# A two-layer-type graph network on one core: in the first layer ScalarE instead of VectorE builds the one-hots of the gathered rows

## The chip, the cores and the metric

One core of a Trainium2 chip runs the whole program in one launch. The metric is the device time in microseconds (us). TensorE (PE in the profile; its weight loads are PEld), VectorE (DVE), ScalarE (ACT), GpSimd (POOL) and SyncE (SP, which here issues DMAs) each run an instruction stream of their own and meet at semaphores.

## The reference, cut to what matters

```python
h = relu(layernorm(x))                      # x: 6250 nodes x 128
for i in range(3):                          # first network: three mean-aggregating layers
    xp  = relu(h @ lin_w[i].T + lin_b[i])
    agg = segment_sum(xp[src], dst, n) / cnt        # 106250 edges, sorted by dst
    h   = agg @ linl_w[i].T + linl_b[i] + h @ linr_w[i].T
    if i != 2: h = layernorm(relu(h), ln_g[i], ln_b[i])
x = x + h
h = relu(layernorm(x))                      # second network: one message passing layer with edge features
m = relu(concat(h[src], h[dst], edge_attr) @ msg_w1 + msg_b1) @ msg_w2 + msg_b2
agg = segment_sum(m, dst, n) / max(cnt, 1)
out = x + relu(concat(h, agg) @ upd_w1 + upd_b1) @ upd_w2 + upd_b2
```

The change touches only the `segment_sum(xp[src], dst)` of layer i = 0.

## The kernel before, in words

The 6272 padded nodes are 49 tiles of 128. Each of the three layers goes over the destination nodes in 17 steps; step 0 covers 128 nodes and each of steps 1 to 16 covers 384. Of these 384, the sum for 256 nodes comes from a dense adjacency block (`ring`, 49 tiles x 256 columns, bf16) multiplied with the node table in three bf16 parts (`tab`, 9 matmuls per pair index, line 679). The other 128 nodes take the gathered route: GpSimd gathers the rows of their edges from DRAM into `rows3` (seen as `own` in the profile, line 610), 17 chunks of 128 edges per step in six groups of up to three, and PE multiplies each chunk with a one-hot matrix `hotg` (seen as `onehot`) that says which of the 128 nodes an edge belongs to.

In layer 0 the adjacency blocks do not exist yet. Step s sums with block s while block s+1 is built, 16 "pairs" of 16 columns each. For pair i:

- DVE `make_hot(i)` writes three 128x392 one-hots and a small one (lines 1416, 1418) and three wider ones (`make_lo`, line 1404), for some pairs one or two further chunks (lines 1438 to 1442). It runs at most four pairs ahead of PE. At i = 0, 4, 8, 12 it first reads chunk bounds from SBUF into registers (`pairs.load`, line 406, a TENSOR_LOAD on the engine's queue).
- PE `make_pair(i)` multiplies them into `ps_x` or `ps_b`, in turn, and then does nine matmuls of the running sum.
- ACT `keep_pair(i)` copies the 128x800 result to `ring` (line 1094) and `place_pair` prepares three numbers for a pair eight later (line 1084). PE can start pair i+2 only when pair i was copied out.

When ACT has copied pair 15, SP stores the finished block to DRAM (`adj_dram<-ring`, line 523, 3136 KB).

Between the pairs stands the tail of the step before. ACT `collect` (after its pair 2, line 1105) and `keep_root` (after its pair 3, line 1110) copy out what PE's `project` (after PE's pair 3) needs and makes; DVE `measure` (after DVE's pair 5, lines 1515 to 1535) takes `projected` and `root_kept`; ACT `spread` (pair 5, line 1114, a Sqrt), DVE `normalise` (pair 7), PE `flip` (pair 7), ACT `features` (pair 8), PE `feed` (pair 10), ACT `first_part` (pair 11) and DVE `split_parts` (at the step's end, lines 1561 to 1566) follow.

The six groups of gathered rows: DVE `make_near(j)` makes the one-hots of group j after its pairs 2, 4, 6, 9, 11, 13, one instruction per chunk (line 1460: is the column number equal to the edge's place?). Ahead of the first group it reads the window's bounds into registers (`near.load`, line 443, also a TENSOR_LOAD) and computes the places `relw` (line 1455). PE `sum_near(j)` uses them after its pairs 4, 6, 8, 11, 13, 15. `hotg` has 12 slots, so four groups are alive at a time; `near_used` counts the groups that PE has finished. In steps 1 to 15 of layer 0 all of this lies between the pairs; in step 16 and in layers 1 and 2 no block is built.

Of the kernel before, what the change touches and what calls it, by code (L numbers as in the profile page):

```python
# [8 lines left out]
P = 128  # L9
# [32 lines left out]
GP = 17  # L42
# [24 lines left out]
def gnn_kernel(nc, x, src_c, dst_c, dst_g, dst_r, edge_t, consts, codes, bases, pair_bases, mats, rows, cols, out):  # L67
    ctx = ExitStack()
    with ctx:
# [81 lines left out]
        relw = sb("relw", [P, 2, GP])  # L151
        idxg = sb("idxg", [P, 2, GP], I32)
# [78 lines left out]
        idx_made, near_made, near_hot, near_used = (sem(n) for n in ("idx_made", "near_made", "near_hot", "near_used"))  # L231
        more_in, more_idx, more_rel, more_hot, more_used = (
# [57 lines left out]
        class Step:  # L290
            def __init__(self, g, like, with_prev=True):
# [13 lines left out]
                self.makes = like + 1 < NBK  # L305

# [36 lines left out]
        HOT_AT = (2, 4, 6, 9, 11, 13)  # L343
# [316 lines left out]
        def _(pe):  # L660
# [130 lines left out]
            def sum_near(s, j):  # L791

                pe.wait_ge(near_hot, s.group(j) + 1)
                pe.wait_ge(s.rows_sem(j), s.rows_value(j))
                for i in chunks(j):
                    last = sum_rows(s, rows3[:, s.slot(i), :], hotg[:, s.slot(i), :])
                last.then_inc(near_used, 1)
# [242 lines left out]
        def _(act):  # L1040
# [56 lines left out]

            def collect(s):

                n = s.w + s.w // P if s.layer == 0 else s.w  # L1100
                act.wait_ge(summed_up, s.g + 1)
                act.wait_ge(projected, s.g + LEAD)
                if s.layer == 0:
                    act.wait_ge(rc_made, s.g + 1)
                nc.scalar.activation(total[:, 0:n], sums[s.par][:, 0:n], ACT.Copy).then_inc(averaged, 1)
# [32 lines left out]
            def steps_of(s):  # L1138
                after = {2: collect, 3: keep_root, 5: spread, 8: features, 11: first_part}
                if s.makes:  # L1140
                    n = s.then()
                    for i in range(PB):
                        keep_pair(n, i, (n.g - n.par) * 8 if s.like else None)
                        if i < PH:
                            place_pair(n, i + PH)
                        else:
                            place_pair(n.then(), i - PH)
                        if s.prev and i in after:
                            after[i](s.prev)
# [76 lines left out]
        def _(dve):  # L1226
# [37 lines left out]
            dve.memset(least[:, :, :], float(NT))  # L1264
            dve.memset(eps[:, :], EPS).then_inc(ready, 1)
# [184 lines left out]

            def make_near(s, j):

                if j == 0:
                    near.load(s)
                    dve.tensor_scalar(relw[:, s.odd, :], dst_f[:, bass.ds(near.first(), GP)],
# [128 lines left out]
            def steps_of(s):  # L1584
                after = {5: measure, 7: normalise}
                if s.makes:
# [6 lines left out]
                    for i in range(PB if s.like else 0):  # L1593
                        make_hot(s.then(), i)
                        if s.near and i in HOT_AT:
                            make_near(s, HOT_AT.index(i))
# [173 lines left out]
```

## Time and profile before

| | |
|---|---|
| three runs, us | 2783.02, 2784.12 (median), 2787.86 |
| profiled execution, us | 2783.33 |
| its span, us (first to last instruction) | 2781.5 |
| first `relw` of layer 0 with a block to build, last such | 183.7, 765.4 |
| PE, DVE, ACT busy over the span | 82%, 52%, 19% |

The profiled execution is 1.8 us longer than its span. The layer that the change touches lies between about 180 and 800 us; the busy shares over the whole span say little about it.

### The profile page before, as it was taken

How to read it: one execution, taken by the hardware profiler on the slowest of the kernel's cores; microseconds unless marked ns; L12 is line 12 of the kernel's file. 1: busy time of each engine (PE TensorE's matmuls, PEld its weight loads, DVE VectorE, ACT ScalarE, POOL GpSimd, SP SyncE). 2: the span in 40 equal slices, each digit the busy share in tenths (PEclk: the TensorE clock that was granted, in tenths of full speed). 3: DMA queues.
4: the chain of work that ended last, by engine and by line, in shares of the span. 5: the costliest groups of instructions: out<-in, count | busy, mean ns of one | idle time of the engine just before them, and what ended most of it. 6: DMA issues, size and time to landing. Idle time of an engine off the chain costs nothing.

```text
span 2781.5 us, 71683 instructions
## 1 busy us (share of the span) xinstructions
PE 2288.5 (82%) x21578; PEld 1980.1 (71%) x21579; DVE 1437.2 (52%) x4965; ACT 534.9 (19%) x961; POOL 1696.8 (61%) x1810
## 2 busy tenths in 40 slices
PE   2488888888887899997999996887887777888786
PEld 2356666666676788886888885776777776877775
DVE  8588888888852333322333333444454444444443
ACT  1244444444420001100111111011111111101110
POOL 2024544544435777765777765777777777777774
PEclk8799999999999999998999997999989999899888
DMA  4334434434455776666776666555554554555453
GB/s 128 94 104 152 139 123 150 148 113 153 138 161 197 241 240 221 239 188 214 252 241 226 236 224 213 157 158 148 164 163 151 166 165 152 171 157 170 149 165 83
DMA packets 253824, 476.52 MB, mean 171 GB/s; under 512 B 126845, under 2 KB 191755, under 8 KB 247146
## 3 DMA queue, kind: packets, MB, share of 16 engines
q1 hardware_dynamic: 172506, 325.70, 34.1%
q0 software_dynamic: 68400, 142.83, 18.5%
q10 hardware_dynamic: 12768, 6.42, 0.8%
q14 instruction: 109, 0.89, 0.1%
q8 instruction: 41, 0.67, 0.1%
HBM read 384.85 MB, written 89.95 MB: 171 GB/s over the span
## 4 chain that ended last, share of the span: by engine, by line
PE 24%; issue 19%; POOL 19%; DVE 16%; DMA 14%; DVEq 6%; ACT 1%; POOLq 1%; SPq 1%; ACTq 0%
POOL rows_g L654 11%; PE ps_h L679 10%; POOL own L610 7%; DMA own<-parts_dram,idxg 6%; DMA rows_g<-table,idx 4%; DVE own L1416 3%; DVE own L1404 3%; DMA idx<-src_c 3%; PE ps_h L952 2%; PE ps_b L980 2%; PE ps_t L679 2%; PE ps_x L980 2%; DVEq L406 1%; DVE onehot L1460 1%; PE ps_x L679 1%
## 5 line engine op out<-in xcount | busy, mean ns | idle before, releaser
L610 POOL DMA_INDIRECT own<-parts_dram,idxg x816 | 791.2, 970 | 561.9 <-PE ps_h L679 302.3
L654 POOL DMA_INDIRECT rows_g<-table,idx x832 | 809.4, 973 | 265.9 <-issue 247.5
L679 PE MATMUL ps_h<-ring,tab 128*128 128x256 bf16 (+2 forms) x7497 | 923.2, 273 | 3.7 <-issue 1.5
L679 PEld LDWEIGHTS ps_h<-ring,tab 128*128 128x128 bf16 (+1 forms) x7497 | 716.6, 99 | 129.6 <-issue 14.0
L952 PE MATMUL ps_h<-onehot,tab 128*128 x2432 | 324.5, 295 | 72.2 <-issue 54.5
L952 PEld LDWEIGHTS ps_h<-onehot,tab 128*128 128x128 f32 x2432 | 305.9, 207 | 78.8 <-issue 77.6
L1179 ACT ACTIVATE tab<-rows_g 128x1024 f32<-128x1024 f32 x104 | 110.0, 1057 | 955.7 <-DVE rows_g L1665 939.5
L679 PE MATMUL ps_h<-onehot,own 128*128 128x128 bf16 x2448 | 191.8, 221 | 77.5 <-DMA own<-parts_dram,idxg 70.4
L1416 DVE TENSOR_SCALAR own<-iota,rows_g 128x392 bf16<-128x392 f16 x792 | 215.5, 327 | 58.0 <-issue 29.4
L679 PEld LDWEIGHTS ps_h<-onehot,own 128*128 128x128 bf16 x2448 | 162.3, 98 | 88.1 <-issue 45.0
L1640 DVE SCALAR_TENSOR_TENSOR onehot<-ps_t,con,dst_f 128x1024 f32 x152 | 194.2, 1278 | 9.5 <-issue 8.9
L980 PE MATMUL ps_b<-tab 128*128 x1848 | 136.5, 237 | 68.6 <-DVE tab L1656 67.6
L980 PEld LDWEIGHTS ps_b<-tab 128*128 x1848 | 125.0, 106 | 77.3 <-issue 74.0
L679 PE MATMUL ps_x<-own 128*128 128x400 bf16 x528 | 119.4, 343 | 66.4 <-DVE own L1404 57.0
L1404 DVE TENSOR_SCALAR own<-iota,onehot 128x128 bf16<-128x128 f16 (+1 forms) x792 | 171.4, 280 | 0.0
L980 PE MATMUL ps_x<-tab 128*128 x1800 | 128.3, 226 | 39.7 <-DVE tab L1656 35.8
L1460 DVE TENSOR_SCALAR onehot<-iota,relw 128x128 bf16<-128x128 f16 x816 | 154.3, 269 | 9.4 <-PE ps_h L679 2.5
L679 PE MATMUL ps_t<-mat,small 128*128 128x128 f32 x980 | 157.7, 295 | 0.6 <-ACT small L1124 0.6
L1665 DVE TENSOR_TENSOR rows_g<-ps_x,rows_g 128x1024 f32<-128x1024 f32 x52 | 63.7, 1225 | 175.3 <-DMA rows_g<-table,idx 159.6
L980 PEld LDWEIGHTS ps_x<-tab 128*128 x1800 | 113.4, 101 | 53.3 <-issue 48.4
L1094 ACT ACTIVATE ring<-ps_x 128x800 bf16<-128x800 f32 x132 | 110.4, 837 | 189.9 <-PE ps_x L679 189.8
L679 PEld LDWEIGHTS ps_t<-mat,small 128*128 128x128 f32 x980 | 141.0, 197 | 5.6 <-ACT small L1124 1.0
(199 smaller groups left out, 2397.8 us busy)
## 6 DMA issues: line engine op xcount, KB each, us to landing
ring<-adj_dram SPq DMA_DIRECT2D x32, 3136.0 KB
tab<-edge_t SPq DMA_DIRECT2D x104, 512.0 KB
tab<-dst_g SPq DMA_DIRECT2D x104, 512.0 KB
adj_dram<-ring SPq DMA_DIRECT2D x16, 3136.0 KB, 11.0
rows_g<-table,idx POOLq DMA_INDIRECT x832
own<-parts_dram,idxg POOLq DMA_INDIRECT x816
small<-xt_dram SPq DMA_DIRECT2D x48, 192.0 KB, 4.0
parts_dram<-tab SPq DMA_DIRECT2D x96, 96.0 KB
```

What stands on the lines that cost most here:

```text
L610: pool.indirect_dma_start(rows3[:, s.slot(i), :], None, parts_dram[s.layer % 2], bass.IndirectOffsetOnAxis(ap=idxg[:, s.odd, i:i + 1], axi ...
L654: pool.indirect_dma_start(rows_g[:, s, k, :], None, table, bass.IndirectOffsetOnAxis(ap=idx[:, s, k:k + 1], axis=0),).then_inc(gathered[s] ...
L679: return nc.tensor.matmul(at, lhs, rhs, start=start, stop=stop, skip_group_check=True)
L952: last = nc.tensor.matmul(ps_a[:, bass.ds(v % 2, 1), 0:P], rows_of(k), hs[:, :, k, :], start=(k == 0), stop=(k == K - 1))
L980: last = nc.tensor.matmul(acc[:, k * P:(k + 1) * P], onehot_t[:, bass.ds(q % 2, 1), k * P:(k + 1) * P], q_parts[:, part, bass.ds(n * P, P) ...
L1094: nc.scalar.activation(ring[:, par, :, i * 2 * TW:(i + 1) * 2 * TW].rearrange("p s (k t) -> p s k t", k=2), got.rearrange("p k (s t) -> p ...
L1179: nc.scalar.activation(msg[s % 2], rows_g[:, s, :, :].rearrange("p k f -> p (k f)"), ACT.Relu) \
L1404: return dve.tensor_scalar(to, iota[:, shift:shift + to.shape[-1]], place_of, None, ALU.is_equal)
L1416: dve.tensor_scalar(mov[:, r, k, 0:CODES], iota[:, :], code[:, bass.ds(first + k, 1)], None, ALU.is_equal)
L1460: last = dve.tensor_scalar(hotg[:, s.slot(i), :], iota[:, 0:P], relw[:, s.odd, i:i + 1], None, ALU.is_equal)
L1640: dve.scalar_tensor_tensor(onehot[:, bass.ds(v % 2, 1), :, :].rearrange("p s k n -> p (s k) n"), ps_iota.rearrange("p (a n) -> p a n", a=1 ...
L1665: dve.tensor_tensor(r, ps_m[s % 2][:, :], r, ALU.add).then_inc(m_sum, 1)
```

## The change

In steps 1 to 15 of layer 0, DVE no longer runs `make_near`. `place_near` at the step's start (ahead of pair 0) reads the bounds and computes the places with the sign turned. ACT then makes the one-hots of each group in two passes: `apart_near` after its pairs 0, 2, 4, 6, 9, 11 writes |column - place| per chunk (Abs, bias = the negated place) into a new buffer `apart` that holds one group, and `light_near` after its pairs 1, 3, 5, 7, 10, 12 writes Relu(1 - that) over the whole group into `hotg`. PE waits for `near_lit` instead of `near_hot` there. Step 16 of layer 0 and the other layers keep `make_near` on DVE.

```diff
+        one = sb("one", [P, 1])
+        apart = flat[:, 3 * NCOL + 3 * MORE:3 * NCOL + 3 * MORE + GJ * P // 2].bitcast(BF16)
...
+                self.lit = self.near and self.makes
...
-        HOT_AT = (2, 4, 6, 9, 11, 13)
+        APART_AT = (0, 2, 4, 6, 9, 11)
+        LIT_AT = (1, 3, 5, 7, 10, 12)
...
             def sum_near(s, j):
-                pe.wait_ge(near_hot, s.group(j) + 1)
+                if s.lit:
+                    pe.wait_ge(near_lit, s.group(j) + 1)
+                else:
+                    pe.wait_ge(near_hot, s.group(j) - ((NBK - 2) * GN - 1))
...
+            def apart_near(s, j):
+                if j == 0:
+                    act.wait_ge(near_made, s.window + 1)
+                if not isinstance(s.window, int) or s.group(j) > 0:
+                    act.wait_ge(near_lit, s.group(j))
+                for k, i in enumerate(chunks(j)):
+                    last = nc.scalar.activation(apart[:, k * P:(k + 1) * P], iota[:, 0:P], ACT.Abs,
+                                                bias=relw[:, s.odd, i:i + 1])
+                last.then_inc(near_apart, 1)
+            def light_near(s, j):
+                n = len(chunks(j))
+                act.wait_ge(near_apart, s.group(j) + 1)
+                act.wait_ge(near_used, s.group(j) + 1)
+                at = s.slot(j * GJ)
+                nc.scalar.activation(hotg[:, at:at + n, :].rearrange("p s n -> p (s n)"), apart[:, 0:n * P], ACT.Relu,
+                                     bias=one[:, 0:1], scale=-1.0).then_inc(near_lit, 1)
...
                         else:
                             place_pair(n.then(), i - PH)
+                        if s.lit and i in LIT_AT:
+                            light_near(s, LIT_AT.index(i))
+                        if s.lit and i in APART_AT:
+                            apart_near(s, APART_AT.index(i))
                         if s.prev and i in after:
                             after[i](s.prev)
...
+            def place_near(s):
+                near.load(s)
+                if not isinstance(s.window, int) or s.window >= 2:
+                    dve.wait_ge(near_apart, (s.window - 1) * GN)
+                dve.tensor_scalar(relw[:, s.odd, :], dst_f[:, bass.ds(near.first(), GP)],
+                                  con[:, bass.ds(s.tile + C_BASE, 1)], -1.0, ALU.subtract, ALU.mult) \
+                    .then_inc(near_made, 1)
...
                     for i in range(PB if s.like else 0):
+                        if s.lit and i == 0:
+                            place_near(s)
                         make_hot(s.then(), i)
-                        if s.near and i in HOT_AT:
-                            make_near(s, HOT_AT.index(i))
                         if s.prev and i in after:
                             after[i](s.prev)
```

Where this puts the instructions is seen in the order of the built programs. On DVE before, in the loop over the steps of layer 0, this stands behind pair 2 (branches left out): the bounds, the places and the first group's one-hots, then pair 3.

```order
L443 TENSOR_LOAD gspan
L446 ISA
L1455 ISA
L1455 TENSOR_SCALAR relw<-dst_f,con 128x17
...
L1460 TENSOR_SCALAR onehot<-iota,relw 128x128 x3
...
L1416 TENSOR_SCALAR own<-iota,rows_g 128x392
```

On DVE in the change, the same place of the loop has only the pairs, and the bounds and places stand at the loop's start, ahead of the read of pair 0's bounds (line numbers are those of the changed kernel: 448 is `near.load`, 1489 the places, 411 `pairs.load`, 1449 the first one-hot of pair 0).

```order
L448 TENSOR_LOAD gspan
L1488 REGISTER_ALU
L451 ISA [waits near_apart]
L1489 ISA
L1489 TENSOR_SCALAR relw<-dst_f,con 128x17
L411 ISA
L411 REGISTER_ALU
L411 TENSOR_LOAD rows_g
L1446 ISA
L417 ISA [waits built]
L1449 TENSOR_SCALAR own<-iota,rows_g 128x392
```

So the register read of the window moved from behind pair 2 to the step's start, and 17 one-hot instructions per step are gone from DVE.

On ACT before, a step of the loop begins like this: pairs 0 to 2, `collect` (line 1105), pair 3, `keep_root` (line 1110); register instructions are left out.

```order
L1094 ACTIVATE ring<-ps_x 128x50x16 [waits built]
...
L406 TENSOR_LOAD rows_g
...
L1084 ACTIVATE onehot<-rows_g 128x3
...
L1105 ACTIVATE small<-ps_h 128x387 [waits rc_made,projected,summed_up]
...
L1110 ACTIVATE small<-ps_t 128x384 [waits measured,root_made]
```

On ACT in the change the same stretch reads as follows (1102 is `keep_pair`, 1113 Abs, 1123 Relu, 1133 `collect`, 1138 `keep_root`).

```order
L1102 ACTIVATE ring<-ps_x 128x50x16 [waits built]
...
L1113 ACTIVATE rows_g<-iota,relw 128x128 [waits near_lit]
L1113 ACTIVATE rows_g<-iota,relw 128x128 x2
...
L1123 ACTIVATE onehot<-rows_g,one 128x384 [waits near_used,near_apart]
...
L1113 ACTIVATE rows_g<-iota,relw 128x128 x2
L1133 ACTIVATE small<-ps_h 128x387 [waits rc_made,projected,summed_up]
...
L1123 ACTIVATE onehot<-rows_g,one 128x384 [waits near_used,near_apart]
L1138 ACTIVATE small<-ps_t 128x384 [waits measured,root_made]
```

Six Abs and two Relu now stand ahead of `keep_root`, three Abs directly ahead of `collect`. The built program of the change has one ACT_TABLE_LOAD on ACT, at the program's start, as the one before has.

## Rows read from the trace of the kernel before

**Rows 1.** Busy time by stretch: ten steps of layer 0, one period, and 3.8 us after.

```profile
core 0: us, PE busy (x) PEld busy (x) DVE busy (x) ACT busy (x) POOL busy (x), PEclk, DMA share, GB/s
280.00:700.00 420.00, 366.81 (x3256) 281.55 (x3257) 354.55 (x1766) 192.08 (x379) 191.22 (x207) 0.98 0.42 138
402.67:443.72 41.05, 35.39 (x318) 27.12 (x318) 35.08 (x177) 18.78 (x37) 19.55 (x21) 1.00 0.43 142
443.72:447.50 3.78, 3.78 (x27) 2.87 (x28) 3.69 (x20) 1.02 (x2) 0.00 (x0) 0.64 0.10 28
```

**Rows 2.** The chain that ended last, 280 to 700 us, by line.

```profile
by line: issue 23.2%; DVE own L1416 14.7%; DVE own L1404 14.1%; DVEq L406 4.8%; DVE onehot L1460 4.6%; DVE own L1418 4.0%; DVEq L1429 3.5%; DVEq L443 2.8%; PE ps_h L679 2.7%; DVE onehot L1438 2.4%; DVE onehot L1440 1.9%; DVE relx L1442 1.5%
```

**Rows 3.** Line 1455, 180 to 790 us: durations, first and last start.

```profile
L1455 DVE TENSOR_SCALAR relw<-dst_f,con x15: 234/235/236, 183.7 to 765.4; 128x17 f32 x15
```

**Rows 4.** Timeline of PE, 402 to 445 us: start, us, [idle before <-releaser].

```profile
402.67 0.85 PE L679 MATMUL ps_x<-own 128*128 128x400 bf16 x4 [1.41 <-DVE own L1404]
...
426.55 0.85 PE L679 MATMUL ps_x<-own 128*128 128x400 bf16 x4 [1.63 <-DVE own L1404]
...
432.96 0.85 PE L679 MATMUL ps_b<-own 128*128 128x400 bf16 x4 [0.93 <-DVE own L1404]
...
437.17 0.51 PE L679 MATMUL ps_x<-onehot 128*128 128x400 bf16 x2 [0.20 <-DVE onehot L1404]
...
443.72 0.85 PE L679 MATMUL ps_x<-own 128*128 128x400 bf16 x4 [2.64 <-DVE own L1404]
```

**Rows 5.** Timeline of DVE, 402 to 440 us.

```profile
402.48 0.57 DVE L1460 TENSOR_SCALAR onehot<-iota,relw 128x128 bf16<-128x128 f16 x3
402.96 0.78 DVE L1416 TENSOR_SCALAR own<-iota,rows_g 128x392 bf16<-128x392 f16 x3
...
439.62 0.87 DVE L1522 SCALAR_TENSOR_TENSOR small<-ps_t,rc,small 128x128 f32<-128x128 f32 x3
```

**Rows 6.** Register reads by line, stretch (L443: 200-780, 780-1640; L406: 420-422.5, 422.5-425).

```profile
L443 DVEq TENSOR_LOAD <-gspan x14: 1799/1889/2018, 223.1 to 763.1; - x14
L443 DVEq TENSOR_LOAD <-gspan x32: 528/539/784, 797.5 to 1623.1; - x32
L406 DVEq TENSOR_LOAD <-rows_g x1: 614/614/614, 421.8 to 421.8; - x1
L406 PEldq TENSOR_LOAD <-rows_g x1: 1610/1610/1610, 424.7 to 424.7; - x1
```

**Rows 7.** SP's issue of the block store at 424 us, and DMA landing (280 to 700).

```profile
423.96 0.36 SPq L523 DMA_DIRECT2D adj_dram<-ring  x1
...
adj_dram<-ring SPq DMA_DIRECT2D x10, 3136.0 KB, 11.0
```

**Rows 8.** ACT's groups, 280 to 700 us: count | busy us, mean ns | idle before.

```profile
L1084 ACT ACTIVATE onehot<-rows_g 128x3 f32 x164 | 47.5, 290 | 15.4 <-issue 13.8
L1121 ACT ACTIVATE small<-ps_t,col 128x384 f32<-128x384 f32 x11 | 7.2, 653 | 0.0
L1105 ACT ACTIVATE small<-ps_h 128x387 f32<-128x387 f32 x10 | 4.8, 484 | 0.0
```

**Rows 9.** Timeline of ACT, 401 to 436 us.

```profile
401.05 0.29 ACT L1084 ACTIVATE onehot<-rows_g 128x3 f32 x1
401.24 0.28 ACT L1114 ACTIVATE std<-mv,eps 128x3 f32<-128x3 f32 x1
...
427.43 0.84 ACT L1094 ACTIVATE ring<-ps_x 128x800 bf16<-128x800 f32 x1 [3.67 <-PE ps_x L679]
...
431.09 0.84 ACT L1094 ACTIVATE ring<-ps_x 128x800 bf16<-128x800 f32 x1 [0.35 <-PE ps_x L679]
...
433.85 0.84 ACT L1094 ACTIVATE ring<-ps_b 128x800 bf16<-128x800 f32 x1 [1.36 <-PE ps_b L679]
...
435.78 0.49 ACT L1110 ACTIVATE small<-ps_t 128x384 f32<-128x384 f32 x1 [0.91 <-PE ps_t L679]
```

**Rows 10.** Line 1052, the whole span: the table load.

```profile
L1052 ACT ACT_TABLE_LOAD  x1: 1283/1283/1283, 15.5 to 15.5; - x1
```

More of the change, by code:

```diff
@@ L231, in gnn_kernel @@
         idx_made, near_made, near_hot, near_used = (sem(n) for n in ("idx_made", "near_made", "near_hot", "near_used"))
+        near_apart, near_lit = sem("near_apart"), sem("near_lit")
         more_in, more_idx, more_rel, more_hot, more_used = (
@@ L1264, in _ @@
             dve.memset(least[:, :, :], float(NT))
+            dve.memset(one[:, :], 1.0)
             dve.memset(eps[:, :], EPS).then_inc(ready, 1)
@@ L1454, in make_near @@
                     near.load(s)
+                    if s.like == NBK - 1:
+                        dve.wait_ge(near_apart, (NBK - 2) * GN)
                     dve.tensor_scalar(relw[:, s.odd, :], dst_f[:, bass.ds(near.first(), GP)],
```

## Prediction

> **What bounds the kernel now.** I first read the busy times of a stretch inside layer 0. From 280 to 700 us PE is busy 367 of 420 us, DVE 355 and ACT 192 [rows 1], so either PE or DVE could set the pace and ACT stands idle more than half of the time. The chain that ended last decides between the two: it runs almost wholly through DVE's lines and DVE's queue, with only 2.7% on the largest PE line [rows 2]. The gathered rows' one-hots (L1460) have 4.6% of it, the window's register read (DVEq L443) 2.8%, not counting the "issue" share around them.
>
> The period of a step follows from the line that computes the places: 15 starts from 183.7 to 765.4 us [rows 3], 14 periods, 41.55 us each. I work in one of them, from PE's pair 6 at 402.67 to PE's pair 6 at 443.72, 41.05 us [rows 1]. Within it PE waits four times: 1.63 us before pair 0, then 0.93, 0.20 and 2.64 us [rows 4]. The last three are true waits for DVE, 3.77 us. The first, which the view puts down to DVE, I take as PE's own: its register read at 424.7 took 1.61 us [rows 6]. So PE alone would need about 41.05 - 3.77 = 37.3 us.
>
> That register read shows a second thing. The window's read on DVE takes 1.80 to 2.02 us in 14 steps of layer 0, but 0.54 us in the 32 later ones [rows 6]; DVE's read at 421.8 took 0.61 [rows 6]. The slow ones stand where the block store is under way: SP issues it at 423.96, 3136 KB, landing 11.0 us later [rows 7], while the window's read comes behind DVE's pair 2. A read ahead of the store is quick, one during it slow; that the store is the cause is argued from the times only.
>
> **DVE's part of the change.** Three one-hots delay the next instruction from 402.48 to 402.96, 0.48 us [rows 5], 0.16 each; 17 are 2.75 us per step. The places (0.235 us, [rows 3]) stay. The window's read goes from behind pair 2 to the step's start, where DVE's read was quick: 1.89 - 0.54 = 1.35 us less [rows 6]. Bounds: nothing less if the slowness came with the instruction and not the place; and the read of pair 0's bounds now stands 0.8 us later (0.54 + 0.24), so that it may become slow itself, up to 1.3 us back. I take 1.35 because all quick rows are away from the store. DVE by itself then needs 41.05 - 4.1 = 36.95 us.
>
> **ACT's part.** Abs and this Relu do not occur in the trace's layer 0 at these sizes. The nearest rows: a bias-carrying ACTIVATE over three columns takes 290 ns, a copy of 387 columns 484, and one of 384 with scale and bias from memory 653 [rows 8]; 800 columns take 0.84 us [rows 9]. The slope between 387 and 800 columns is 0.86 ns a column, so that Abs over 128 is 290 + 108 = 398 ns and Relu over 384 is 618 ns. Two neighbours start 0.19 us apart though the first lasts 0.29 [rows 9], so 0.10 us of each is overlapped: 0.30 and 0.52 in sequence. A step adds 17 x 0.30 + 5 x 0.52 + 0.41 (two chunks) = 8.1 us to ACT's 18.8 [rows 1], 26.9 of some 38: room overall.
>
> The Trainium skill ("ScalarE: Activation LUTs", Rules for kernel authors) speaks against such a move: elementwise Relu, add and the like belong on VectorE, which it calls up to about three times as fast in bf16. Our rows give that ratio, 1.42 us on ACT against 0.48 for a group. If the engines' work were simply added up, the rule would make a step 5.3 us longer and the time some 2863 us, on the side of the slower rival below. The trace does not bear out that reading, as ACT idles; what is left of it is the place of the work, which comes next.
>
> **Where ACT's work lies on the path.** DVE's `measure` needs `root_kept`, which ACT gives at 435.78 + 0.49 = 436.27, and which in turn lies behind ACT's pairs 0 to 3. From the copy of pair 0 at 427.43 to 436.27 ACT idles 0.35 + 1.36 + 0.91 = 2.62 us [rows 9] and works 6.22. In the change two groups of Abs and two Relu come into this stretch: 6 x 0.30 + 2 x 0.52 = 2.84 us. If ACT then has no gap, `root_kept` comes at 427.43 + 6.22 + 2.84 = 436.5. DVE started the step that needs it at 439.62 [rows 5]; by its own savings it would be there at 439.62 - 4.1 = 435.5, so it waits 1.0 us. What follows up to PE's pair 6 (the rest of `measure`, pair 6 on DVE) is unchanged, so that the period is 3.1 us shorter: 37.95, longer than PE's 37.3 and DVE's 36.95. This chain is the new bound.
>
> Bounds for ACT's price: from below Abs 0.19 (the three-column spacing) and Relu 0.38 (the 484 ns copy less the overlap), 1.9 us, `root_kept` at 435.55, and PE's own 37.3 decides, 3.77 us saved; from above Abs 0.48 (the 387-column row without overlap) and Relu 0.65, 4.2 us, `root_kept` at 437.85, 1.8 us saved. I take the middle, as the slope fits rows of the same engine.
>
> **Other edits at nothing.** PE's new wait costs nothing as long as ACT is under three pairs late: group j is lit after ACT's pair 1, 3, 5, 7, 10, 12 and used after PE's pair 4, 6, 8, 11, 13, 15; if that cover went, PE would wait with the pairs behind it. `light_near` waits for slots that PE freed four groups ago. The Abs wait for ACT's own earlier Relu, a pair back. Step 16 and layers 1 and 2 are as before.
>
> **Sum.** 3.1 us in this period; I take 3.0 for the mean step, since pair 0's bounds are read nearer to the store: 15 x 3.0 = 45. From the profiled execution, 2783.3 - 45 = 2738.3; the median of the three runs is 0.8 above that execution, so 2739. Changes under 0.2%, 5.6 us, can't be told from none.
>
> **Rivals.**
> - *The forecast*, ACT's chain to `measure` sets the pace: 1.8 to 3.6 us a step, 2729 to 2757. Chance 0.57.
> - *ACT's work is wholly hidden*, because Abs is cheaper or the places in the two steps of the loop lie better: 3.77 us by PE, up to 4.1 by DVE. After the 2.64 us wait the granted clock fell to a mean of 0.64 for 3.8 us [rows 1], the lower of the two levels for a part of it; shorter waits would give such stretches back to PE. 2722 to 2727. Chance 0.17.
> - *Late copies take a good part of it.* PE may start pair i+2 only after ACT has copied pair i, and twelve of sixteen pairs now carry Abs or Relu behind their copy. If each of the twelve holds PE by 0.2 us, 2.4 us go and 0.7 stay: 2773; with 0.1 us, 2755. For it: three Abs and `collect` in one pair add 1.4 us, where ACT's gaps in the rows are 0.35 to 1.36. Against it: two PSUM buffers let ACT lag a whole pair. Chance 0.18.
> - *Slower.* The same chain with dear passes: from 2.84 us upward every further us in ACT's pairs 0 to 3 delays `root_kept` by one. At 6.0 us (twice my price) `measure` starts when it does now, and nothing is won; at 8 us, 1.0 for each of the eight instructions, the step is 2.0 longer and the time 2783 + 30 = 2813. Against it: no ACT row of up to 387 columns is over 0.65. Chance 0.03, and 0.03 for within 0.2%.
> - *Function tables change places in each step.* A table load takes 1.28 us and stands once, at the start, in the trace [rows 10]; the changed program has one as well. Were Abs in another set than Sqrt, two loads around the Sqrt of each step, 2.57 us, would lie on ACT, at most 39 us in all if nothing hid them, and eat the gain: 2777. Chance 0.02, half of it slower.
>
> The Trainium skill ("ScalarE: Activation LUTs", Table sets: the hidden batching unit) has cheap functions such as Relu and Abs in every set, so that none is switched for; the single load agrees.
>
> **How the numbers follow.** Faster: 0.57 + 0.17 + 0.18, less 0.01 for the third's slow end, and no share of the table case: 0.91. Same 0.05, slower 0.04. The range takes in DVE's and PE's own bounds at the low end, with 3 us for the clock (2719), and at the high end the late copies up to 1.2 us a step left (2766). That leaves out about 0.15.
>
> **What would show it.** Right: the period of the places' line falls to about 38.5 us; DVE's register read of the window takes about 0.55 us in layer 0; Abs 0.40 and Relu 0.62 us; ACT's busy time grows by some 120 us to 155, DVE's falls by 40; DVE waits about 1 us at L1522's counterpart for ACT; PE's waits before pair 6 shrink to about 1 us. Wrong: a slow window read at the step's start; PE waiting for `ring` copies on ACT at many pairs, or for `near_lit`; Abs of over 0.5 us.

## The result and the profile after

The changed kernel takes 2762.46 us (median of 4 runs, 2759.33 to 2767.29), the kernel before 2785.99 (4 runs, 2783.02 to 2789.58) beside it: a ratio of 0.9917, 95% interval 0.9900 to 0.9934. It is 23.5 us faster, where 45 were forecast. The sign and the range held; the likeliest case, in size and in mechanism, did not. The profiled execution of the changed kernel took 2763.45 us, its span is 2761.7.

The page of the changed kernel, its part 1:

```profile
PE 2292.0 (83%) x21578; PEld 1984.7 (72%) x21579; DVE 1393.9 (50%) x4711; ACT 646.4 (23%) x1306; POOL 1685.6 (61%) x1810
```

ACT's busy time grew from 534.9 to 646.4 us and DVE's fell from 1437.2 to 1393.9: the work moved as the diff says. The rows that answer to [rows 3, 6, 8, 10], from the changed kernel's groups by line (lines 1489 and 448 up to the end of layer 0, lines 1113 to 1138 from 280 to 700 us; for ACT: count | busy us, mean ns | idle before):

```profile
L1489 DVE TENSOR_SCALAR relw<-dst_f,con x15: 234/235/456, 179.6 to 745.9; 128x17 f32 x15
L448 DVEq TENSOR_LOAD <-gspan x15: 533/547/656, 178.9 to 745.0; - x15
L1113 ACT ACTIVATE rows_g<-iota,relw 128x128 bf16<-128x128 f16 x180 | 58.7, 388 | 0.0
L1123 ACT ACTIVATE onehot<-rows_g,one 128x384 bf16<-128x384 bf16 x64 | 37.5, 585 | 0.0
L1138 ACT ACTIVATE small<-ps_t 128x384 f32<-128x384 f32 x10 | 4.9, 486 | 0.3 <-PE ps_t L684 0.2
L1060 ACT ACT_TABLE_LOAD x1 | 1.3, 1283 | 15.3 <-DVE tab L1317 15.3
```

Abs is 0.388 us (0.398 forecast); Relu is 0.602 in the median over both widths (0.618 forecast for 384 columns); one table load stands as before. The window's read takes 0.53 to 0.66 us in all of layer 0, where it took 1.89. Yet the period of the places is (745.9 - 179.6) / 14 = 40.45 us, not the 38.5 forecast. Everything that was priced came out as priced, and half of the gain is missing.

DVE's timeline in the changed kernel shows where. The first piece is at the loop's return to its head (it comes every second step, since the loop's body is two steps), the second at the step that follows without a return:

```profile
380.85 0.56 DVE L1610 TENSOR_TENSOR tab<-small,tab 128x384 f32 x1
385.30 0.40 DVE L1489 TENSOR_SCALAR relw<-dst_f,con 128x17 f32 x1 [3.89 <-issue]
387.79 0.78 DVE L1449 TENSOR_SCALAR own<-iota,rows_g 128x392 bf16<-128x392 f16 x3 [2.09 <-issue]
...
421.65 0.56 DVE L1610 TENSOR_TENSOR tab<-small,tab 128x384 f32 x1
423.34 0.23 DVE L1489 TENSOR_SCALAR relw<-dst_f,con 128x17 f32 x1 [1.13 <-issue]
424.41 0.78 DVE L1449 TENSOR_SCALAR own<-iota,rows_g 128x392 bf16<-128x392 f16 x3 [0.84 <-PE ps_b L684]
```

At the return 6.38 us pass from the last split operation (its end, 381.41) to the first one-hot of pair 0; in the kernel before it was 1.97. Without a return it is 2.20 us, before 0.95. PE pays for it: its timeline has the wait ahead of pair 0, the only one over 0.5 us between 380 and 425 us.

```profile
389.32 1.51 PE L684 MATMUL ps_x<-own 128*128 128x400 bf16 x4 [6.02 <-DVE own L1437]
390.63 2.13 PE L684 MATMUL ps_h<-ring,tab 128*128 128x256 bf16 x9
...
394.69 0.84 PE L684 MATMUL ps_x<-own 128*128 128x400 bf16 x4
395.37 1.15 PE L684 MATMUL ps_h<-ring,tab 128*128 128x256 bf16 x9
```

It pays a second time: behind the wait the same matmuls take 1.51 and 2.13 us where they take 0.84 and 1.15 a few pairs later. The granted clock stood at the lower of its two levels (1.2 GHz) there. Over the first 7 us from pair 0 it was 0.70 to 0.81 in eight of eleven steps between 268 and 673 us and 1.00 in the other three; in the kernel before it was 0.76 in two of eleven and 1.00 in nine.

The chain of waits takes the return apart (start us, us, what). First the changed kernel:

```profile
381.69 0.07 DVEq L362
381.76 2.28 issue
384.04 0.04 DVEq L362
...
384.25 0.66 DVEq L448
...
385.30 0.14 DVE relw L1489
385.47 0.04 DVEq L411
385.54 1.98 DVEq L411
```

Then the kernel before, at the same return:

```profile
381.91 0.08 DVEq L357
381.99 0.50 issue
382.57 0.10 DVEq L357
382.71 0.07 DVEq L406
382.81 0.81 DVEq L406
```

Two things are dearer. The loop's jump leaves 2.28 us with nothing on the engine where it left 0.50; it is so in every return of the changed kernel (2.24 to 2.56, against 0.47 to 0.50). And pair 0's read of its bounds takes 1.98 us where it took 0.81: it now falls into the block store, which SP issues at 384.24. Behind the reads the changed kernel's list of DVE's waits from 280 to 690 us (us in total, times, longest) has this:

```profile
DVE relw L1489 <- issue: 25.0, 10, 4.0
DVE own L1449 <- issue: 23.6, 22, 2.1
DVE own L1449 <- PE ps_x L684: 6.5, 5, 2.4
DVE small L1566 <- PE ps_t L684: 6.4, 5, 1.6
DVE own L1449 <- PE ps_b L684: 3.5, 3, 1.7
DVE small L1566 <- ACT small L1138: 2.2, 2, 1.4
...
DVE degree L1559 <- ACT small L1133: 1.2, 2, 0.7
```

The same list of the kernel before:

```profile
DVE relw L1455 <- issue: 19.0, 10, 2.1
DVE own L1416 <- issue: 16.7, 15, 2.2
DVE own L1416 <- PE ps_b L679: 13.6, 10, 2.0
DVE own L1416 <- PE ps_x L679: 2.0, 1, 2.0
```

The sum of the rows on `relw` and `own` is called the **reads' idle time** below: DVE's idle time ahead of the places and the pairs, where the register reads, the jump and waits for free slots lie. It is 51.3 us before and 58.6 after in this stretch.

Laid over DVE's queue records, this idle time splits by what the queue was doing (us a step, before and after): the window's read 1.63 and 0.55, the pairs' reads 2.24 and 2.66, the jump 0.24 and 1.12, all else 1.05 and 1.35. So the window's read did become cheap, and the jump is the largest of the items that grew.

### The profile page after: what moved, and what is told of

The parts are those of the page before. It is cut to its first block, busy times and chain, and to the rows that moved or that the text cites. A ratio compares the mean times of both kernels' runs of the same rounds, so it can differ in the third digit from the quotient of the medians.

```text
span 2761.7 us, 71891 instructions
## 1 busy us (share of the span) xinstructions
PE 2292.0 (83%) x21578; PEld 1984.7 (72%) x21579; DVE 1393.9 (50%) x4711; ACT 646.4 (23%) x1306; POOL 1685.6 (61%) x1810
## 4 chain that ended last, share of the span: by engine, by line
PE 29%; issue 17%; POOL 17%; DMA 16%; DVE 13%; DVEq 4%; ACT 1%; SPq 1%; ACTq 0%; POOLq 0%
PE ps_h L684 14%; POOL rows_g L659 12%; DMA own<-parts_dram,idxg 8%; POOL own L615 5%; DMA rows_g<-table,idx 4%; DMA idx<-src_c 3%; DVE own L1437 2%; PE ps_t L684 2%; DVE own L1449 2%; PE ps_b L988 2%; PE ps_x L988 2%; PE ps_x L684 2%; PE ps_h L960 1%; DVEq L411 1%; PE ps_b L684 1%
## 5 line engine op out<-in xcount | busy, mean ns | idle before, releaser
L1437 DVE TENSOR_SCALAR own<-iota,onehot 128x128 bf16<-128x128 f16 (+1 forms) x792 | 165.4, 269 | 0.0
L1709 DVE TENSOR_TENSOR rows_g<-ps_b,rows_g 128x1024 f32<-128x1024 f32 x52 | 63.7, 1224 | 164.5 <-DMA rows_g<-table,idx 133.7
L1566 DVE SCALAR_TENSOR_TENSOR small<-ps_t,rc,small 128x128 f32<-128x128 f32 x147 | 42.8, 345 | 201.0 <-PE ps_t L684 194.4
```

Source lines behind the costliest of these rows:

```text
L1437: return dve.tensor_scalar(to, iota[:, shift:shift + to.shape[-1]], place_of, None, ALU.is_equal)
L1566: last = dve.scalar_tensor_tensor(z[:, c], ps_proj[:, c], rc[:, bass.ds(s.tile + h, 1)], root[:, c], ALU.mult, ALU.add)
L1709: dve.tensor_tensor(r, ps_m[s % 2][:, :], r, ALU.add).then_inc(m_sum, 1)
```

## The experiments

Theory S: the gain is lost at DVE's step start, to the jump and to the reads. Theory C: it is lost on ACT, whose passes hold up `collect`, `keep_root` or the copies. Each ran beside the kernel before on its chip: e1, e2, e3 and e5 on one, e4, e7, e8 and e9 on a second, e6, e10, e11 and e12 on a third, e13 and e14 together. "Step" is the mean of 13 steps of layer 0 in the profiled execution, from one start of DVE's last split operation to the last (before: 260.77 to 796.78; after: 263.53 to 780.97); "reads" is the reads' idle time from 280 to 690 us, divided by 410 and multiplied by the step.

| kernel | median us | ratio, interval | step us | reads us/step |
|---|---|---|---|---|
| before | 2785.99 | | 41.23 | 5.16 |
| after | 2762.46 | 0.9917, 0.9900-0.9934 | 39.80 | 5.69 |
| e1_early | 2758.65 | 0.9914, 0.9898-0.9931 | 39.16 | 5.86 |
| e2_pad128 | 2768.69 | 0.9946, 0.9926-0.9967 | 40.23 | 5.92 |
| e3_unroll | 2742.52 | 0.9854, 0.9837-0.9872 | 38.12 | 2.79 |
| e5_tail_first | 2762.23 | 0.9923, 0.9906-0.9940 | 39.73 | 5.83 |
| e4_noabs | 2765.48 | 0.9932, 0.9909-0.9955 | 39.78 | 6.04 |
| e7_pad56 | 2755.61 | 0.9894, 0.9872-0.9917 | 39.18 | 5.27 |
| e8_before_unroll | 2751.90 | 0.9886, 0.9862-0.9911 | 38.77 | 3.09 |
| e9_before_pad60 | 2797.89 | 1.0043, 1.0026-1.0059 | 41.81 | 5.79 |
| e6_before_head | 2771.92 | 0.9966, 0.9950-0.9982 | 40.31 | 4.50 |
| e10_unroll_tail | 2742.54 | 0.9865, 0.9844-0.9886 | 37.94 | 2.59 |
| e11_unroll_noabs | 2739.30 | 0.9845, 0.9825-0.9864 | 37.95 | 2.82 |
| e12_unroll_early | 2739.76 | 0.9846, 0.9822-0.9869 | 37.99 | 2.80 |
| e13_after_sliver | one run, other work | | 38.48 | 4.66 |
| e14_before_sliver | one run, other work | | 38.86 | 2.90 |

**e1_early: the places a step earlier.**

```diff
-                        if s.lit and i == 0:
-                            place_near(s)
...
+                if s.layer == 0 and s.makes and s.then().lit:
+                    place_near(s.then())
                 if s.prev:
                     split_parts(s.prev)
```

(Its first and last window are made as the loop's borders ask.) 

> The change, with the places of the next step made at the end of the step (behind the one extra chunk, ahead of the split of the parts) and not at its start; step 16 of the layer uses the places with turned sign. Theory S (the gain was lost at the step's start on DVE: there the return to the loop's head waits 2.28 us for code in place of 0.50, and the read of pair 0's bounds takes 1.98 us in place of 0.81 since it now falls into the block store, in every second step): the return still waits 2.2 us, but pair 0's read stands 0.8 us earlier and takes under 1.0 us, so 6 x 1.2 = 7 us less, 2755 us. Theory C (the gain was lost on ACT, whose passes lie ahead of the copies that measure needs): no change, 2762 within 4 us.

2758.65 us, 3.8 less than after. Pair 0's read came ahead of the store and fell to 0.62 us, but the jump still cost 2.28 (2.25 to 2.50 in six returns), and the reads' idle time did not shrink: later pairs' reads met the store instead. By the ratios (0.9914 and 0.9917) it can't be told from no help, and the jump is the part that stays.

**e2_pad128: the loop moved in the code.**

```diff
+            with dve.If(0 < pairs.is_over()):
+                for _ in range(128):
+                    dve.reg_mov(leftover, 0)
             run_steps(dve, steps_of)
```

> The change, with 128 register moves on DVE ahead of the loops over the steps, in a branch that is not taken, so that only the place of the loop in DVE's code shifts. Theory S, if the wait at the return to the loop's head hangs on where the loop lies in the code: the 2.28 us become another value, 0.5 at best, and the time follows with 6 x 1.8 to 6 x 3.0 us, 2745 to 2752; if it hangs on something else, the 2.28 us stay and so does the time, 2762. Theory C: 2762 whatever the wait does, as ACT sets the pace.

2768.69 us, and the jump at 2.23 to 2.57. The compiled program holds none of the register moves, so that the loop moved by two instructions only, and its ratio's interval overlaps with after's. It tells nothing for or against the code's place; e7 repeats it with instructions that stay.

**e3_unroll: DVE's loop written out.** Steps 2 to 15 of layer 0 stand one behind the other on DVE; the other engines keep their loop.

```diff
+                if l == 0 and eng is nc.vector:
+                    for g in range(a, b):
+                        do(Step(g, g))
+                else:
                     with nc.Fori(0, (b - a) // 2, engines=[eng.engine], hint_back_edge=True) as i:
```

> The change, with DVE's loop over steps 2 to 15 of layer 0 written out, the other engines' loops kept. Theory S: no return on DVE, so the 2.28 us go in six steps and pair 0's read with them comes ahead of the store: 6 x (2.3 + 1.2) = 21 us less at most, 2741 to 2750, and PE's waits of 4 to 6 us before pair 0 in every second step fall to 1 to 2 us. Theory C: PE's waits before pair 0 shrink but reappear behind measure, time 2755 to 2762.

2742.52 us, 19.9 less than after. That it lies within 4 us of the forecast for the change itself is a coincidence, as e8 shows below. The reads' idle time halves, and DVE now waits for ACT. DVE's waits in e3, from 280 to 690 us:

```profile
DVE degree L1563 <- ACT small L1137: 13.8, 9, 3.1
DVE small L1570 <- ACT small L1142: 12.0, 8, 1.5
DVE own L1453 <- issue: 12.0, 17, 1.9
DVE own L1453 <- PE ps_b L688: 6.3, 6, 1.9
DVE relw L1493 <- issue: 6.1, 11, 0.8
```

This is S, with C's wait behind it. Whether that wait decides is for e10 and e11 to show.

**e5_tail_first: ACT does `collect`, `keep_root` and the rest for the step before ahead of the passes.**

```diff
+                        if s.prev and i in after:
+                            after[i](s.prev)
                         if s.lit and i in LIT_AT:
                             light_near(s, LIT_AT.index(i))
                         if s.lit and i in APART_AT:
                             apart_near(s, APART_AT.index(i))
-                        if s.prev and i in after:
-                            after[i](s.prev)
```

> The change, with ACT's work for the step before (collect, keep_root, spread, features, first_part) put ahead of the two new passes in each pair. Theory S: 2762 within 4 us, the waits at the step's start stay. Theory C: collect comes 0.95 us earlier and keep_root 0.5 to 1.4 us, DVE's waits of 1.3 to 1.6 us ahead of line 1566 go in most of 15 steps, 15 x 1.0 = 15 us less, 2747.

2762.23 us against 2762.46: no change. The order on ACT is not where the gain went.

**e4_noabs: Abs over one column per group.**

```diff
-                for k, i in enumerate(chunks(j)):
-                    last = nc.scalar.activation(apart[:, k * P:(k + 1) * P], iota[:, 0:P], ACT.Abs,
-                                                bias=relw[:, s.odd, i:i + 1])
-                last.then_inc(near_apart, 1)
+                i = j * GJ
+                nc.scalar.activation(apart[:, 0:1], iota[:, 0:1], ACT.Abs,
+                                     bias=relw[:, s.odd, i:i + 1]).then_inc(near_apart, 1)
```

> The change without most of the first pass: one Abs of a single column per group stands for two or three of 128 columns, and the second pass works on a constant, so the one-hots are not the reference's. ACT loses about 0.9 us of work in each of six pairs. Theory C: root_kept comes 1.5 to 2 us earlier, DVE's waits ahead of line 1566 go, 15 x 0.7 to 15 x 1.0 us less, 2747 to 2752. Theory S: the step's start is as in the change, 2762 within 5.

2765.48 us: leaving out most of ACT's new work gains nothing. The jump costs 2.25 to 2.53 as before. C falls for the looped kernel.

**e7_pad56 and e9_before_pad60: the loop's place in the code, both ways.** 56 instructions that are never executed stand ahead of the changed kernel's loop, 60 ahead of the loop of the kernel before.

```diff
+            with dve.If(0 < pairs.is_over()):
+                for _ in range(56):
+                    dve.memset(relx[:, 3:4], 0.0)
             run_steps(dve, steps_of)
```

> The change, with 56 real DVE instructions in a branch that is not taken, ahead of the loop over the steps: the loop's code moves by 58 instructions and nothing else changes. (The moves of the earlier run e2_pad128 were dropped by the compiler as they all wrote the same; it shifted the loop by 2 instructions only.) Theory S with code place: the wait at the return to the loop's head falls from 2.28 us towards the 0.50 of the kernel before, pair 0's read then lies ahead of the store again, 6 x 1.8 to 6 x 3.0 = 11 to 18 us less than the change, 2744 to 2751. Theory S without code place: the 2.28 us stay, 2762. Theory C: 2762.

> The kernel before, with 60 real DVE instructions in a branch that is not taken ahead of the loop over the steps. Theory S with code place: the wait at the return rises from 0.50 to about 2.3 us in six steps, 11 us or more slower, 2793 to 2800. Theory S without code place, and theory C: as before, 2784 within 5.

The chain of waits at a return in e7:

```profile
380.66 0.50 issue
...
381.37 0.82 DVEq L448
...
382.82 0.89 DVEq L411
```

And in e9, the kernel before with its loop moved:

```profile
387.66 2.49 issue
...
390.46 0.85 DVEq L406
```

The same code costs 0.50 or 2.3 to 2.7 us per return, by its place alone. In e9, where nothing else differs, the time rises by 12 us (2797.89 against 2786.1 of the kernel before on that chip; six returns by 1.8 are 10.8). In e7 it falls by 6.9 us (the intervals of the two ratios overlap, so that the six returns of 0.48 to 0.50 us in the trace are the evidence, more than the time), less than the 11 that six returns would give: the reads' idle time still is 5.27, as before the change, since DVE is earlier and pair 4's read now meets the store (idle 2.20 us in the return step, at 393.01, and 2.73 in the one before it, at 352.05; in the changed kernel 0.72 at 395.49 and 2.06 at 351.05).

**e8_before_unroll: the kernel before with DVE's loop written out**, the edit of e3. 

> The kernel before, with DVE's loop over steps 2 to 15 of layer 0 written out: the control for e3_unroll. If e3 won only by getting rid of the dear return that the change brought (theory S), this gains the cheap return alone, 6 x 0.5 us and some register work, 2772 to 2782. If writing out saves register and address instructions in every step, it gains in every step and in like measure as e3 over the change, 20 us, 2764.

2751.90 us: 34 us faster without the change, more than either expectation. The returns were worth 6 x 0.50 = 3 us of it; the reads' idle time fell by 2.07 us a step. The window's read still took 1.7 to 1.9 us, but in seven of ten steps DVE's queue began it 1.3 to 1.6 us before the engine ran out of work (0.1 to 0.6 us in the kernel before): written out, the queue has 140 instructions a step where it had 185. Against e3 the change then is worth 9.4 us (2738.2 to 2746.1 against 2746.7 to 2755.7, on two chips, with ratios whose intervals touch), 0.65 us a step. So most of what e3 gained over after is not a part of the forecast 45 that came back; it is a second gain that either kernel can have, and the two overlap.

**e6_before_head: the move of the read alone.** VectorE still makes all one-hots.

```diff
+                        if s.near and i == 0:
+                            place_near(s)
                         make_hot(s.then(), i)
```

> The kernel before, with one thing of the change: VectorE reads the window and makes the places at the step's start, ahead of pair 0, and still makes all one-hots. Its loop stands at the same instruction number as in the kernel before, so that the return should cost 0.5 us as there. By the step of my sum (window's read 1.35 us quicker, pair 0's read as before) 15 x 1.35 = 20 us faster, about 2766. By theory S the read of pair 0 takes over the slowness (0.8 to about 2 us in return steps, 0.6 to about 1.1 in the others), so that 0.2 to 0.6 us a step stay: 2777 to 2784. Theory C has no ACT work here and expects what my sum says.

2771.92 us (12 runs, 2762.6 to 2782.3; the kernel before beside it 2784.07): 12 us between the medians, by the ratio 5 to 14, between the two expectations. The return costs 0.50 (the loop stands where it stood), and the timeline of DVE shows where the slowness went:

```profile
379.88 0.24 DVE L1453 TENSOR_SCALAR relw<-dst_f,con 128x17 f32 x1 [1.86 <-issue]
381.09 0.91 DVE L1416 TENSOR_SCALAR own<-iota,rows_g 128x392 bf16<-128x392 f16 x3 [0.97 <-issue]
...
390.65 0.79 DVE L1416 TENSOR_SCALAR own<-iota,rows_g 128x392 bf16<-128x392 f16 x3 [1.91 <-PE ps_b L679]
```

Pair 0's read stays quick here, but pair 4's idle time is 1.91 us (before 0.89 in this step). The reads' idle time falls by 0.66 us a step, half of the 1.35 in the sum: the window's read gives 1.00 and the pairs' reads take 0.42 back. The profiled execution was the fastest of the twelve; by the medians the move is worth 12 / 15 = 0.8 us a step.

**e10, e11, e12: what bounds the kernel once the jump is gone.** They are e3 with the edit of e5, of e4 and of e1 added, in this order.

> The changed kernel with VectorE's loop written out (2742.5 in e3_unroll) and, on ACT, collect, keep_root and the other work for the step before put ahead of the passes. With the return's cost gone, theory C can be right on what is left: if the passes ahead of collect and keep_root hold DVE (waits of 1.1 to 3.1 us for them in e3_unroll), these waits fall below 1 us and the time to about 2720 to 2730. If the copies of ACT or the start set the pace, or the Relu now come late for PE, it stays at 2740 to 2745 or rises.

> The changed kernel with VectorE's loop written out, and Abs cut to one column per group (the one-hots are not made rightly then; about 4.5 us of ACT's work a step is left out). In the looped kernel the same cut gained nothing. If ACT's price is what holds the written-out kernel, DVE's waits for collect and keep_root shrink and the time falls to 2710 to 2728; if it stays at 2740 to 2745, ACT's work is not the bound there either.

> The changed kernel with VectorE's loop written out and the window's read and the places made at the end of the step before, so that pair 0's read comes first at the step's start. Theory S: without the return's cost, the start shortens by another 0.4 to 1.4 us on DVE; if DVE's start is on the path, 2725 to 2738. If ACT's collect is what DVE waits for (theory C), the same time is spent waiting there: 2738 to 2745.

2742.5, 2739.3 and 2739.8 us: all within e3's spread. e12 came out where its expectation put theory C; e10 and e11, which move or leave out ACT's work, speak against C, as neither came near the 2720 to 2730 and the 2710 to 2728 that a bound on ACT would have given. DVE's waits in e11 from 280 to 690 us show why:

```profile
DVE small L1570 <- PE ps_t L688: 17.8, 9, 2.7
DVE own L1453 <- PE ps_b L688: 9.4, 7, 1.9
...
DVE own L1453 <- PE ps_x L688: 6.9, 6, 2.3
DVE degree L1563 <- ACT small L1136: 6.6, 6, 2.8
```

Take ACT's work away, and the wait of `measure` turns to PE. The step stays at 37.95 us. PE is busy 381.7 us of 410 in e3 and 383.3 in e11. What is left of its idle time is mostly its own register read: in the ten steps of e11 in which PE waits over 0.9 us for pair 0, it starts 0.25 us after that read (0.60 to 2.05 us long), and DVE's one-hot had been ready for 0.4 to 2.2 us. So PE with its own register reads is the bound there, near the 37.3 that the prediction worked out. C falls here too.

**e13 and e14: the block store nearly taken away, in each kernel.** The loads of the blocks in layers 1 and 2 are cut in the same way, so that only layer 0 can be compared.

```diff
-                    sp.dma_start(adj_dram[bass.ds(s.u, 1), :, :, 0:s.dw].rearrange("b p s n -> (b p) s n"),
-                                 ring[:, s.par, 0:NT, 0:s.dw]).then_inc(adj_out[s.par], 16)
+                    sp.dma_start(adj_dram[bass.ds(s.u, 1), :, 0:1, 0:s.dw].rearrange("b p s n -> (b p) s n"),
+                                 ring[:, s.par, 0:1, 0:s.dw]).then_inc(adj_out[s.par], 16)
```

> The changed kernel with the block store cut to one of its 49 slices, and the loads of the blocks in layers 1 and 2 to one slice too (layers 1 and 2 then work on old data, so the whole time isn't comparable; layer 0's steps are). If the store is what slows the register reads: pair 0's read on return takes about 0.6 instead of 1.98 us, pair 4's idle time falls under 0.6 us, while the return itself still costs 2.3 us. DVE's idle time ahead of the places and the pairs falls from 58.6 us in the stretch from 280 to 690 us to about 35 to 42, and a step from 39.8 us to 37.5 to 38.5. If the reads are slow for another reason, these idle times stay as they are and the step at 39.8.

> The kernel before with the same cut of the store and the loads (only layer 0's steps are comparable). If the store slows the reads: the window's read in layer 0 falls from 1.89 to about 0.54 us without being moved, pair 4's idle time falls as well, and a step from 41.2 us to 38.5 to 39.5. If the place of the instruction or its operand is what is slow, it stays at 1.8 to 2.0 us.

The window's read in e14 (first row, up to 790 us), and the reads of pairs' bounds from 280 to 690 us in e13 (second row):

```profile
L443 DVEq TENSOR_LOAD <-gspan x16: 543/550/556, 178.8 to 759.2; - x16
```

```profile
L411 DVEq TENSOR_LOAD <-rows_g x43: 596/605/870, 279.9 to 683.9; - x43
```

With the store the window's read took up to 2.02 us in the kernel before, and a pair's up to 2.32 in the changed one. In the kernel before, of the 28 reads that DVE began within 11 us of a store's issue (200 to 790 us) 25 took over 0.9 us, and none of the 43 others. Without the store none on DVE is over 0.88, wherever it stands, and the step of the kernel before falls by 2.4 us to 38.86. The store slows the reads; this is shown now and no longer argued from the times. In e13 the jump still costs 2.2 to 2.65 us, so that it is another thing than the store. Unlike what was expected, e13's reads' idle time stays at 4.66: the jump (1.33 us a step), reads of ordinary length (1.91) and the instructions around them are what is left.

## Why the prediction was right in sign and wrong in size

**The step that failed** is the second term of DVE's part: the window's read goes to the step's start, "1.35 us less", and the rest of the start costs what it did. The start grew instead, and DVE stayed the bound at 39.80 us a step, so that ACT's chain, which was to be the new one at 37.95, never set the pace. By step:

| term, us a step | forecast | measured |
|---|---|---|
| one-hots off DVE | -2.75 (17 x 0.16 is 2.72) | -2.89 (43.3 us of busy time / 15) |
| reads and jump | -1.35 | +0.53 (5.69 - 5.16) |
| `measure` waits | +1.0 | +0.95 ((6.4 + 2.2 + 1.2) us / 10.3 steps) |
| sum | -3.1 | -1.41 |

The step measured 1.43 shorter, and 15 x 1.43 = 21.5 us of the 23.5. The one term is 1.9 us a step off, 28 us in all: it more than fills the gap of 21.5 us between 45 and 23.5. It holds two mistakes:

- *The slow read isn't a property of the instruction that was moved.* The store slows whatever read falls into its 11 us (e14). To move one read out of it moves the later ones in: pair 0's at the return, pair 4's in e6 and e7. The prediction named pair 0's read as a bound, "up to 1.3 us back", and then took the other end of it; it did not name pair 4's. In the changed kernel the window's read gave 1.08 us a step and the pairs' reads took 0.42 back; by e6 the move alone is worth 0.66 us a step.
- *The jump was no term at all.* Its 0.50 us were seen in no row, since they were part of a 1.98 us "issue" in the kernel before. The changed code moved the loop, and each return then cost 2.24 to 2.56. In a kernel where nothing else differs, e9, this is 12 us; e7 gives 7 of them back. This is the larger share of the two in the returns, 1.8 of the 4.4 us that the start grew by; the late read is 1.2, and the window's own read with the places about 1.3. Over all steps the jump is 0.88 us a step, nearly half of the 1.9.

That the range held is luck: 2762.5 lies in the part that it took in for late copies, and no late copies came.

**What was right.** The chain showed DVE as the bound, and taking 2.9 us of work from it shortened the step. ACT's prices were within 3%: Abs 0.388 against 0.398, Relu over 384 columns 0.605 against 0.618. The Trainium skill's rule ("ScalarE: Activation LUTs", Rules for kernel authors) that such work belongs on VectorE did not decide: with ACT's time added up the kernel would have been slower, and it is faster, as ACT idles.

**Right by luck.** The wait of `measure` came with its forecast size, but not from ACT's chain: 6.4 of the 9.8 us stand behind PE's `ps_t`, in five of ten steps, and only 2.2 behind `keep_root` and 1.2 behind `collect`. All five of those steps are among the eight whose pair 0 began at the lower clock. One of the prediction's rivals had shorter waits give such stretches back to PE; by the trace's clock records PE stood at the lower level for 13.7 us of the stretch from 280 to 690 before and 27.3 after. No run holds the clock, so that this link from the late start over the clock to `measure` is argued from the rows.

**The rivals.** *Late copies:* no copy of ACT stands in PE's waits of the changed kernel, which are for DVE's pairs (28.8 us on the row that leads) and "issue". *Slower by dear passes* and *tables that change places:* neither the prices nor the loads are there. *ACT hidden, PE decides:* not in the changed kernel as it is, but in e10 to e12, where the step is 37.94 to 37.99; that this is the period which the prediction had reached by another road, ACT's chain, is a coincidence. *The forecast:* its mechanism, ACT's chain as the new bound, is refuted by e4, e5 and e11: cutting or moving ACT's work changed nothing in either form of the kernel.

Of the signs that were named, "places' period about 38.5" was wrong; "window's read 0.55", "Abs 0.40, Relu 0.62" and "DVE -40" (-43.3) were right, "about 1 us at `measure`" in size only; "ACT +120 to 155" was a little high (+111.5), and PE's waits before pair 6 shrank further than the 1 us named (over 0.8 us in two of ten steps). None of the named signs of being wrong came, though the mechanism was wrong. PE's wait ahead of pair 0 at a return, 4.1 to 6.0 us in five of them, was among neither kind.

**What stays open.** Why the same loop costs 0.50 us at one place in the code and 2.3 at another. The trace has the code packets (queue of kind "instruction") around the jump: at 382.2 and 384.8 us in the changed kernel, behind the branch, and at 378.2 and 383.3 in the kernel before, the first of them ahead of it. All returns are alike in this: in the 42 dear ones (after, e1, e2, e4, e5, e9, e13) a packet starts 0.4 to 1.0 us behind the branch and DVE goes on 1.1 to 1.5 us after that packet's end; in the 24 cheap ones (before, e6, e7, e14) the nearest packet ahead of the branch starts 2.1 to 4.4 us before it. That the late packet is what the jump waits for fits, down to the length of the single jumps, but no run here moves the packet alone, and why it comes in time at one place is not shown. The Trainium skill ("Runtime: NRT & Kernel Launch", Instruction fetch mechanics) says that a taken branch to code that isn't at hand has to wait for its fetch, and that kernels prefer unrolling for it. The trace agrees that a return can wait, 2.2 to 2.7 us in the dear ones, and that unrolling gains, 20 us in e3 and 34 in e8, though only 3 of these 34 us are returns. The 24 cheap returns, 0.45 to 0.50 us, show that such a branch need not wait.

**The best version** of these is the changed kernel with DVE's loop written out, 2739 to 2743 us in its three full forms (e3, e10, e12), which can't be told apart. It is 41 to 44 us, 1.5%, under the kernel before beside it; writing the loop out alone gives 34 (e8).

## What to carry to other kernels

A duration that is long at one place and short at another belongs to the place: find what is under way there, and ask which instruction will stand in it after the move, not only which one leaves. Where an edit changes the length of the code of an engine that loops, compare the idle time of the jump itself before and after, since it can cost more than the edit saves; a written-out loop on the pacing engine tells in one run how much can be had, though not how much of it is the jump (3 of the 34 us in e8). And close the account by terms per step: here the three measured terms sum to -1.41 against -1.43, so that no other large term is missing. Such an account shows where the time went; why it went there took the runs.

## What the hardware showed that was not expected

- A return to the head of DVE's loop left the engine idle for 0.45 to 0.50 us (before, e6, e7, e14) or 2.2 to 2.7 us (after, e1, e2, e4, e5, e9, e13), always the one or the other in all returns of a program; unexecuted instructions ahead of the loop, some 60, turned it either way.
- A register read of 0.55 to 0.61 us took up to 2.4 us on DVE and up to 1.8 us on PE in the kernel before while a store of 3136 KB from SBUF was under way (some of them in [rows 6]); with the store cut to 1/49 the longest on DVE was 0.88.
- A read of two values took 0.55 us and one of eight (a pair's bounds) 0.61: a read costs by the read, hardly by the value.
